# Cross attention: queries at the end of the step in the outputs' bank, value products of both halves as one job

### What is the reference?

```python
ci = rms_norm(hidden_states, ln_post_cross_w)
cq = heads(ci @ cq_w, 16, 8)              # width 128 = 16 heads x 8
ckv = encoder_outputs @ ckv_w             # 64 context tokens, width 128
ck, cv = jnp.split(ckv, 2, axis=-1)
ck, cv = (heads(ck, 16, 8), heads(cv, 16, 8))
cctx = sdpa(cq, ck, cv, causal=False)     # softmax over 64 keys
hidden_states = hidden_states + cctx.transpose(0, 2, 1, 3).reshape(b, l, 128) @ cdense_w
```

### Which lines change?

Queries of block u + 1 are now computed in step u, behind its keys and ahead of the projected output of block u - 1; they go into bank 7, the one of the output av1, and have semaphores of their own. The queries of block 1 come in the head, and those of a block 8 that is not used in the last step. The value products of both tiles are six matmuls in a row into two halves of bank 5, released once. The second weighing comes directly behind the first. ScalarE and VectorE copy all values in four instructions each. GpSimd makes the low part of the turned rows before the low parts of the outputs. VectorE adds the projected output a step later, behind the statistics.

```diff
@@ -2115,7 +2115,7 @@
     oh, ol = (place(s, [P, BLK], F32R) for s in ("oh", "ol"))
     ring_x, norm, turned = core.front.ring, core.front.norm, core.front.turned
     xh, xl = turned.xh, turned.xl
-    ring1 = Ring(core, "c1_", (5,), [("q", 1), ("v0", 2), ("v1", 2)])
+    ring1 = Ring(core, "c1_", (5,), [("v", 2)])
     ring_k = Ring(core, "ck_", (4, 5), [("k0", 1), ("k1", 1)])
     ring2 = Ring(core, "c2_", (6, 7),
                  [("pt00", 1), ("pt01", 1), ("pt10", 1), ("pt11", 1), ("av0", 1), ("av1", 1), ("cd", 1)])
@@ -2125,8 +2125,9 @@
     per_head = place("per_head", [P, 2, 2, 2, HD])
     following = NextWeights(core, n + 1)
     arriving, leaving = core.arriving, core.leaving
-    copied, cleared, passed, selected = (core.sem(f"{s}{n}") for s in ("copied", "cleared", "passed", "selected"))
+    copied, cleared, passed, selected, q_full, q_kept = (core.sem(f"{s}{n}") for s in ("copied", "cleared", "passed", "selected", "q_full", "q_kept"))
     tile = lambda k: slice(k * P, (k + 1) * P)
+    q_bank = lambda t: 2 if first(t) else ring2.bank("av1")
 
     with core.block() as block:
         @block.sync
@@ -2139,7 +2140,7 @@
             def bring_context(t):
 
                 if not first(t):
-                    pool.wait_ge(ring1.full_of("v1"), ring1.filled("v1", t - 1))
+                    pool.wait_ge(ring1.full_of("v"), ring1.filled("v", t - 1))
                 for dst, src in zip((ch_b, cl_b), (core.ctx_h, core.ctx_l)):
                     pool.tensor_copy(dst[:, :], f32(src[:, block_tokens(t)])).then_inc(copied, 1)
 
@@ -2155,9 +2156,9 @@
                     soft.low(pool, t, k, ol[:, tile(k)], oh[:, tile(k)])
 
             def late(t):
+                turned.low(pool, t + 1)
                 if t:
                     low_outputs(t - 1)
-                turned.low(pool, t + 1)
                 if t + 2 <= NB:
                     norm.invert(pool, t + 2)
                     bring_context(t + 1)
@@ -2190,30 +2191,32 @@
         def _(pe):
             def project_keys(t):
 
-                for job, before, last in (("k0", ring_x, "xt"), ("k1", ring1, "v1")):
+                for job, before, last in (("k0", ring_x, "xt"), ("k1", ring1, "v")):
                     if not first(t) or job == "k0":
                         pe.wait_ge(before.empty_of(last), before.drained(last, t if job == "k0" else t - 1))
                         pe.wait_ge(core.begun, 1)
                     three(pe, psum[:, ring_k.bank(job), 0:BLK], [w[:, 0:P] for w in ckv],
                           [core.ctx_h[:, block_tokens(t)], core.ctx_l[:, block_tokens(t)]], True, True).then_inc(ring_k.full_of(job), 1)
 
-            def project_queries(t):
-                pe.wait_ge(ring_k.empty_of("k1"), ring_k.drained("k1", t))
+            def project_queries(t, reused=True):
                 pe.wait_ge(turned.split_done, t + 1)
+                if reused:
+                    pe.wait_ge(ring2.empty_of("av1"), ring2.drained("av1", t - 2))
                 for c in range(DC):
-                    done = three(pe, psum[:, ring1.bank("q"), 0:BLK], [w[:, c, :] for w in cq], [xh[:, c, :], xl[:, c, :]],
+                    done = three(pe, psum[:, q_bank(t), 0:BLK], [w[:, c, :] for w in cq], [xh[:, c, :], xl[:, c, :]],
                                  c == 0, c == DC - 1)
-                done.then_inc(ring1.full_of("q"), 1)
-
-            def project_values(t, k):
-                job = f"v{k}"
+                done.then_inc(q_full, 1)
+
+            def project_values(t):
                 pe.wait_ge(copied, 2 * t + 2)
-                pe_wait_free(pe, ring1, job, t)
-                three(pe, psum[:, ring1.bank(job), 0:P], [b[:, tile(k)] for b in (ch_b, cl_b)],
-                      [w[:, P:2 * P] for w in ckv], True, True).then_inc(ring1.full_of(job), 1)
+                pe_wait_free(pe, ring1, "v", t)
+                for k in range(BT):
+                    done = three(pe, psum[:, ring1.bank("v"), tile(k)], [b[:, tile(k)] for b in (ch_b, cl_b)],
+                                 [w[:, P:2 * P] for w in ckv], True, True)
+                done.then_inc(ring1.full_of("v"), 1)
 
             def score(t, k):
-                pe.wait_ge(ring1.empty_of("q"), ring1.drained("q", t))
+                pe.wait_ge(q_kept, t + 1)
                 for job in ("k0", "k1"):
                     pe.wait_ge(ring_k.empty_of(job), ring_k.drained(job, t))
                 if not first(t):
@@ -2230,7 +2233,7 @@
                 job = f"av{k}"
                 for i in range(2):
                     pe.wait_ge(ring2.empty_of(f"pt{k}{i}"), ring2.drained(f"pt{k}{i}", t))
-                pe.wait_ge(ring1.empty_of(f"v{k}"), ring1.drained(f"v{k}", t))
+                pe.wait_ge(ring1.empty_of("v"), ring1.drained("v", t))
                 pe_wait_free(pe, ring2, job, t)
                 pe.wait_ge(selected, 5)
                 for b in range(2):
@@ -2263,35 +2266,33 @@
                 pe.wait_ge(arriving.low_done, NB)
                 project_keys(0)
                 keep_clock(pe, core, 0, 4)
-                project_queries(0)
+                project_queries(0, False)
                 score(0, 0)
                 score(0, 1)
-                project_values(0, 0)
+                project_values(0)
                 leaving.wait(pe, "row_sums_0", "row_sums")
                 keep_clock(pe, core, 7, 6)
                 turn_rows(1)
-                project_values(0, 1)
                 keep_clock(pe, core, 7, 6)
                 project_keys(1)
+                project_queries(1, False)
 
             def step(u):
-                pe.wait_ge(soft.less_done, BT * u - BT + 1)
-                project_queries(u)
                 score(u, 0)
                 turn_probabilities(pe, core, soft, ring2, u - 1, 0)
                 score(u, 1)
                 turn_probabilities(pe, core, soft, ring2, u - 1, 1)
-                pe.wait_ge(ring_k.empty_of("k0"), ring_k.drained("k0", u))
                 weigh(u - 1, 0)
-                project_values(u, 0)
+                weigh(u - 1, 1)
+                project_values(u)
                 turn_rows(u + 1)
-                weigh(u - 1, 1)
-                project_values(u, 1)
                 project_keys(u + 1)
+                project_queries(u + 1)
                 project_out(u - 1)
 
             def tail():
                 pe.wait_ge(soft.less_done, BT * NB)
+                pe.wait_ge(q_kept, NB + 1)
                 keep_clock(pe, core, 3, 2)
                 for k in range(BT):
                     turn_probabilities(pe, core, soft, ring2, NB - 1, k)
@@ -2301,13 +2302,14 @@
 
             sweep(pe, head, step, tail)
 
-        def keep_values(copy, b, t, k):
-
-            job = f"v{k}"
-            src = psum[64 * b:64 * b + 64, ring1.bank(job), 0:P].rearrange("p (a e s d) -> p a e s d", a=4, e=2, s=2)
-            for s in range(2):
-                dst = vals[64 * s:64 * s + 64, 2 * k + b, :, :].rearrange("p a (e w) -> p a e w", e=2)
-                copy(job, ring1.filled(job, t) if s == 0 else None, dst[:, :, :, s * HD:(s + 1) * HD], src[:, :, :, s, :], s == 1)
+        def keep_values(copy, b, t):
+
+            for k in range(BT):
+                src = psum[64 * b:64 * b + 64, ring1.bank("v"), tile(k)].rearrange("p (a e s d) -> p a e s d", a=4, e=2, s=2)
+                for s in range(2):
+                    dst = vals[64 * s:64 * s + 64, 2 * k + b, :, :].rearrange("p a (e w) -> p a e w", e=2)
+                    copy("v", ring1.filled("v", t) if k + s == 0 else None, dst[:, :, :, s * HD:(s + 1) * HD], src[:, :, :, s, :],
+                         k + s == 2)
 
         @block.scalar
         def _(act):
@@ -2319,9 +2321,8 @@
                     done.then_inc(ring1.empty_of(job), 1)
 
             def keep_queries(t):
-                act.wait_ge(ring1.full_of("q"), ring1.filled("q", t))
-                act.activation(q[:, :], psum[:, ring1.bank("q"), 0:BLK], ACT.Copy, scale=float(1 / np.sqrt(HD)))\
-                   .then_inc(ring1.empty_of("q"), 1)
+                act.wait_ge(q_full, t + 1)
+                act.activation(q[:, :], psum[:, q_bank(t), 0:BLK], ACT.Copy, scale=float(1 / np.sqrt(HD))).then_inc(q_kept, 1)
 
             def spread_keys(t):
 
@@ -2339,27 +2340,26 @@
                 keep_queries(0)
                 norm.scale_rows(act, 1)
                 act.wait_ge(cleared, 1)
-                keep_values(copy, 0, 0, 0)
                 soft.exp(act, 0, 0)
+                keep_values(copy, 0, 0)
                 turned.scale(act, 1)
                 turned.high(act, 1)
-                keep_values(copy, 0, 0, 1)
                 spread_keys(1)
+                keep_queries(1)
 
             def step(u):
-                keep_queries(u)
                 soft.exp(act, u - 1, 1)
                 keep_probabilities(act, core, ring2, pt, u - 1, 0)
                 norm.scale_rows(act, u + 1)
                 keep_probabilities(act, core, ring2, pt, u - 1, 1)
```

(24 more changed lines are left out.)

### Where does the old version spend its time?

How to read it: one execution, slowest core, us unless ns; L and a number is a source line. 1 busy time by engine, 2 the same in 40 slices (tenths; PEclk the granted TensorE clock), 3 DMA queues, 4 the chain that set the end, 5 groups by cost and what they waited for, 6 DMA issues and landing times.

```text
span 1155.1 us, 32726 instructions
## 1 busy us (share of the span) xinstructions
PE 1061.4 (92%) x12664; PEld 945.6 (82%) x12664; DVE 725.6 (63%) x1434; ACT 544.2 (47%) x1073; POOL 419.4 (36%) x598
## 2 busy tenths in 40 slices
PE   4999999999989889999978885999979999999998
PEld 3899999899988767777645553999958999998998
DVE  4655544576648877888847883666526545555675
ACT  3665555522234335546447773332336556663231
POOL 3633343211125435243336774332135444332000
PEclk8999999999989989999989997999989999999999
DMA  7212321400000000000001114111113322211000
GB/s 245 48 46 54 75 53 45 117 9 6 15 19 27 21 3 3 3 2 3 20 1 48 56 57 137 43 47 47 38 42 80 76 55 64 54 45 38 27 18 28
DMA packets 56705, 52.40 MB, mean 45 GB/s; under 512 B 4552, under 2 KB 49168, under 8 KB 56528
## 3 DMA queue, kind: packets, MB, share of 16 engines
q1 hardware_dynamic: 54784, 47.21, 15.2%
q0 software_dynamic: 1632, 4.46, 1.1%
q10 hardware_dynamic: 240, 0.06, 0.0%
HBM read 26.28 MB, written 8.65 MB: 30 GB/s over the span
## 4 chain that ended last, share of the span: by engine, by line
PE 66%; issue 15%; POOL 6%; DVE 5%; ACT 3%; DMA 2%; POOLq 1%; SPq 0%; ACTq 0%; DVEq 0%
PE psum L498 18%; PE psum L500 16%; PE psum L499 16%; PE psum L607 4%; PE psum L990 3%; PE psum L971 2%; PE psum L403 2%; POOL p_e L559 1%; PE psum L2225 1%; POOL p_turned_qk L1749 1%; POOL w_l L310 1%; PE psum L2506 1%; DMA p_vals<-p_staged 1%; PE psum L964 1%; DVE p_inv L578 1%
## 5 line engine op out<-in xcount | busy, mean ns | idle before, releaser
L559 POOL TENSOR_TENSOR p_e<-p_e,p_inverse 128x1024 f32<-128x1024 f32 x48 | 91.4, 1904 | 207.5 <-DVE p_inverse L555 207.5
L539 DVE TENSOR_REDUCE p_top<-psum 128x16 f32<-128x1024 f32 x64 | 78.2, 1222 | 136.2 <-PE psum L971 125.5
L498 PE MATMUL psum<-p_xh,w_h 128*128 128x256 f32 x512 | 145.3, 284 | 2.2 <-ACT p_keys L1072 1.7
L500 PE MATMUL psum<-p_xh,w_l 128*128 128x256 f32 x512 | 144.5, 282 | 0.0
L499 PE MATMUL psum<-p_xl,w_h 128*128 128x256 f32 x512 | 144.4, 282 | 0.0
L616 ACT ACTIVATE p_pt<-psum 128x512 f32<-128x512 f32 x128 | 69.6, 594 | 77.3 <-PE psum L607 77.3
L498 PE MATMUL psum<-w_h,p_hid_h 128*128 128x256 f32 (+1 forms) x358 | 103.4, 289 | 0.3 <-DVE x L2608 0.3
L500 PE MATMUL psum<-w_h,p_hid_l 128*128 128x256 f32 (+1 forms) x358 | 100.8, 281 | 0.0
L499 PE MATMUL psum<-w_l,p_hid_h 128*128 128x256 f32 (+1 forms) x358 | 100.6, 281 | 0.0
L498 PEld LDWEIGHTS psum<-p_xh,w_h 128*128 128x128 f32 x512 | 97.3, 190 | 3.6 <-ACT p_keys L1072 2.1
L1320 ACT ACTIVATE p_hid<-psum 128x512 f32<-128x512 f32 x64 | 38.3, 599 | 128.3 <-PE psum L500 128.3
(11 more groups left out here) (275 smaller groups left out, 3080.8 us busy)
## 6 DMA issues: line engine op xcount, KB each, us to landing
p_vals<-p_staged SPq DMA_DIRECT2D x64, 256.0 KB, 4.8
w_raw<-in_w SPq DMA_DIRECT2D x24, 256.0 KB, 3.8
w_raw<-in_w SPq DMA_DIRECT2D x8, 536.0 KB
w_raw<-in_w SPq DMA_DIRECT2D x8, 384.0 KB, 3.4
sorted_in<-x SPq DMA_DIRECT2D x17, 128.0 KB, 2.1
sorted_out<-x SPq DMA_DIRECT2D x17, 128.0 KB, 1.7
raw_w<-in_w SPq DMA_DIRECT2D x4, 512.0 KB, 6.9
out<-x SPq DMA_DIRECT2D x8, 256.0 KB, 2.1
```

The source lines that it names most:

```text
L498: pe.matmul(out, sh, mh, start=start, stop=False)
L500: return pe.matmul(out, sl, mh, start=False, stop=stop)
L539: dve.tensor_reduce(self.top[:, k, :], self.scores(k), AX.X, ALU.max).then_inc(self.top_done, 1)
L559: pool.tensor_tensor(self.e[:, k], self.e[:, k], wide(self.inverse[:, k, :], 2, SEQ), ALU.mult)\
```

### How fast was the old version?

| | |
|---|---|
| median of 3 runs | 1158.74 us (1157.03 to 1159.72) |
| profiled execution | 1156.9 us, span 1155.1 us |
| mean granted TensorE clock | 0.978 |
| TensorE matmul busy | 1061.4 us (92%) |
| VectorE busy | 725.6 us (63%) |
| ScalarE busy | 544.2 us (47%) |
| GpSimd busy | 419.4 us (36%) |
| scores of cross attention, first to last start | 592.4 to 688.5 us |

### What was predicted before the run?

TensorE's list, with its waits for readers of its banks, was taken to set cross attention's pace. Loop -2.1, head -3.3 and tail +1.6 summed to -3.8 us: 1155.0 us, 8 times in 10 between 1151.5 and 1160.0.

### What happened to the run time?

Run time stayed within half a per cent, up by 0.42%.

The changed kernel takes 1163.36 us (median of 5 runs, 1162.98 to 1163.53) against 1158.1 us for the kernel before in the same comparison (1157.03 to 1159.72): a ratio of 1.0042 with a 95% interval of 1.0030 to 1.0055. It is slower by about 5 us, where 3.8 us less had been forecast. The profiled spans are 1161.2 and 1155.1 us.

What follows compares the result with a forecast made beforehand.

Steps and rivals of the forecast that it cites:

- The queries' release: Cross attention step: queries wait for GpSimd's low rows, ending about 11.4 us behind the step's first score, against 11.9 before.
- a next score at 13.05 us: Cross attention loop: after queries (0.8 us) and projected output (0.7 us), next score starts near 13.05 us instead of 13.4.
- six intervals: Cross attention loop: each score-to-score interval gets 0.35 us shorter, giving back 2.1 us in all.
- The head's gain: Head: values as one job let keys follow sooner, step 1's scores at about 602.2 instead of 605.53, minus 3.3 us.
- The tail's loss: Tail: unused queries, later projected output, and turned probabilities waiting for its addition cost plus 1.6 us.
- The named way to the other side: Loop: high part, low part, queries, output chain 0.8 us longer per step, 2.7 us lost, 1161.4 us; slower over 0.2%: 0.15.

### Why was the prediction wrong?

**The main cause of the slower kernel is TensorE's clock.** The change leaves TensorE waiting 1.48 us for ScalarE's scaled rows and 0.9 to 1.1 us for GpSimd's low rows, with only six short key matmuls between the waits. The granted clock then falls from 1.00 to 0.50 in each of the six profiled steps, just when queries, projected output and the next scores follow without a pause on the path that sets the step. With six unread matmuls put into the first wait (and the wait that guards their bank), nothing else altered, the clock stayed at 1.00, steps fell from 14.48 us on average (86.88 / 6) to 12.94 us, and the kernel took 1149.02 us, 0.9910 of the kernel before, instead of 1.0042.

Of the two waits it is the first that matters. With it filled and the second left at 0.93 us, the clock held in six of six steps. With only the second filled it fell in three of six (13.98 to 14.12 us each, against 12.93 to 12.96 where it held), and the kernel took 1154.67 us.

**The queries' release was foreseen rightly.** It was said that GpSimd's low rows would release them 11.4 us behind the step's first score; it was 11.33 us.

**The step that failed: a next score at 13.05 us.** Queries and output were priced at 0.8 and 0.7 us, from a kernel whose clock was 1.00 in every stretch of the loop, and no term asked whether the new waits would leave that clock alone. Up to the next scores the two took 2.85 or 2.86 us in four of the six changed steps and 2.4 to 2.5 us in the others, and in four of six the scores behind them were slow as well. At a clock of 1.00 they take 1.74 us and the step 12.94 us, so the sum was right for a clock that the kernel didn't get. Forecast for six intervals: 2.1 us less; at full clock 2.8 us less (80.45 to 77.63); measured 6.4 us more.

The trace of the kernel before had a warning: in the head, behind a wait of 2.56 us, its clock was 0.50 while it made the keys of block 1.

**The head's gain was right in the main.** Making the values one job lets keys follow without the second tile's wait: 3.3 us less was forecast, 2.92 us less measured from block 0's first scores to block 1's (13.12 to 10.20). A part of it is the clock, which the old wait had lowered and the new head keeps at 1.00; the forecast didn't reckon with that. Another 0.90 us was not forecast at all: block 0's queries, now in a bank that is free, no longer wait for VectorE's spread keys.

**The tail's loss was right in kind.** Forecast 1.6 us; at full clock it is 1.31 us, all of it ahead of the turned probabilities as forecast. With the changed kernel's clock it is 3.93 us.

In the profiles the account closes over the whole stage. From block 0's first keys to the last output it took 117.52 us before (588.49 to 706.01) and 124.06 after (588.15 to 712.21), +6.54: block 0's queries -0.90, head -2.92, six steps at full clock -2.82, their clock +9.25, tail at full clock +1.31, its clock +2.62. Full clock means here the kernel with six unread matmuls in the first wait. The spans differ by 6.1 us, the medians by 5.3.

**The named way to the other side was not the one that came.** It had the chain of ScalarE's high part, GpSimd's low part, queries and projected output take 0.8 us longer, because ScalarE would be late. ScalarE and GpSimd were on time; only the matmuls were slow, by the clock. That its time (1161.4 us) is near the measured one is luck. The related fear, that the projected output behind the queries delays the scores, falls too: with the output put ahead again a step takes 13.48 us at full clock, 0.54 us more, yet that kernel is faster than the changed one (0.9960 against 1.0042 of the kernel before), because in its profiled execution it keeps its clock (three of its ten executions were 6 to 8 us longer than its median at a lower mean clock, and there is no trace of them).

One thing stays open. The kernel with matmuls ahead of the keys gains 7.7 to 13.1 us on the kernel before by its interval, while in the profile its stage is 5.3 us shorter (112.20 against 117.52) and its span 6.6. The kernel with both waits filled has the same stage (112.21 us) and a median of 1152.16 us, 3.1 us longer. With the output put ahead of the queries the stage is 8.1 us shorter than in the changed kernel (115.99 against 124.06), the median 11.4. So a few us of these medians come from code that nobody changed: outside the stage the six profiled executions took 1033.1 to 1037.6 us. Their clock differs there too: from 300 to 350 us it was 0.93 before, 0.97 with the first wait filled and 1.00 with both. What makes it differ was not shown. The changed kernel's loss isn't touched by this, since its time outside the stage (1037.1 us) is within 0.5 us of that of the kernel before (1037.6).

### What carries over to other kernels?

When a change moves the waits of a TensorE that is nearly always busy, ask what the clock will do before pricing the matmuls behind them at their old durations. Look first in the trace at hand for a wait that has already lowered it; here the head had one. The total of the idle time is not the test: the kernel before held its clock with 2.46 us in five waits in that part of a step, and the changed one lost it with about 2.5 us in two waits around a short burst. Price the matmuls behind such waits at both levels: in the step shown, queries and output took 1.6 times as long as at full clock, and the first scores 1.9 times. A few unread matmuls in a free bank, in the longest wait, test that reading cheaply, and here they turn the loss into a gain.

### What did the runs show of the hardware?

Waits of 1.48 and about 1.0 us, with six matmuls of keys between, were enough to bring the granted clock from 1.00 to 0.50. The kernel before held 1.00 with waits of 0.68, 0.41, 0.48, 0.33 and 0.56 us in the same part of a step, and the kernel with the output ahead held it in its profiled execution with 1.48, 0.35, 0.28 and 0.67 us. With 1.48 us ahead of the keys and only the later wait filled, it fell in three of six steps of the same code; with the earlier wait filled and 0.93 us left in the later one, it held in six of six. In the head of the kernel before, the clock was 0.50 while block 1's keys were made, behind a wait of 2.56 us. In the changed step shown, it stayed at 0.50 for at least 4.9 us of full work, from the queries to the turned probabilities.

The Trainium skill, page "TensorE: Matmul & The Clock Gate", section "A second HAM failure mode: psum-queue depth-cycling", tells of a kernel where "the PE micro-idles between MM groups frequently enough that HAM oscillates" between half and full rate; HAM is its name for what grants the clock. This trace agrees: the short stretches of the changed kernel show 1.00, 0.82, 0.50, 0.50, 0.71, 1.00 within one step, and the clock over a whole step is below 1.00 in all six.
